# Two fused graph-attention layers: y kept in its PSUM bank for items 8 to 55, and rstd ahead of xt_lo on GpSimd

## The diff under test

For items 8 to 55 the O product goes into two PSUM banks in turn, ps_o and ps_xt. The sum that makes y is written back over the O product in the same bank, and squares and centred read it there instead of from SBUF. In these items centred waits for the squares (before: for the mean), and TensorE's O product waits for centred and the squares of the item two before it, the last user of its bank. On GpSimd the xt_lo of turned layer-1 items (those that come through xt_mid) is made after var_eps and rstd of the slot instead of before them.

```diff
+    IN_PLACE = range(8, 56)
...
         def o_bank(k):
 
+            if k in IN_PLACE:
+                return (ps_o, ps_xt)[k % 2]
             return ps_h if k == ITEMS - 1 else ps_o
+
+        def y_of(k, it):
+
+            return o_bank(k) if k in IN_PLACE else y[it.n2]
...
                 if later is not None and later.layer == 1 and not later.turned:
                     if k + 2 == POS[1, 0]:
                         pe.wait_ge(w_lo_done, 4)
+                    if k + 2 == UNTURNED[TURNED.start]:
+                        pe.wait_ge(centred_done, IN_PLACE.stop)
+                        pe.wait_ge(square_done, IN_PLACE.stop)
                     pe.wait_ge(mid_done, later.b + 1)
...
-                    wait_items(pe, y_done, before, lag=2 if k == ITEMS else 1)
+                    if IN_PLACE.start + 2 < k <= IN_PLACE.stop + 1:
+                        wait_items(pe, centred_done, before, lag=2)
+                        wait_items(pe, square_done, before, lag=2)
+                    else:
+                        wait_items(pe, y_done, before, lag=2 if k == ITEMS else 1)
                     product(o_bank(k - 1), pt_hi, pt_lo, v_hi[before.n2], v_lo[before.n2]).then_inc(o_psum, 1)
...
-                        last = nc.scalar.activation(square[old.n2][:, c, :], y[old.n2][:, c, :], ACT.Square,
+                        last = nc.scalar.activation(square[old.n2][:, c, :], y_of(k - 2, old)[:, c, :], ACT.Square,
...
-                wait_items(dve, mean_done, it)
+                wait_items(dve, square_done if k in IN_PLACE else mean_done, it)
                 for c in range(LC):
-                    last = nc.vector.scalar_tensor_tensor(centred[it.n2][:, c, :], y[it.n2][:, c, :],
+                    last = nc.vector.scalar_tensor_tensor(centred[it.n2][:, c, :], y_of(k, it)[:, c, :],
...
-                        last = nc.vector.scalar_tensor_tensor(y[old.n2][:, c, :], o_bank(k - 2)[:, c, :],
+                        last = nc.vector.scalar_tensor_tensor(y_of(k - 2, old)[:, c, :], o_bank(k - 2)[:, c, :],
...
-                if later is not None and (later.layer == 0 or later.turned):
+                if later is not None and later.layer == 0:
                     if k + 1 in UNTURNED:
                         wait_items(pool, xt_lo_done, later, lag=1)
                     low_half_of_x(later)
...
                     nc.gpsimd.tensor_tensor(rstd[old.n2][:], var_eps[old.n2][:], minus_half[:],
                                             ALU.pow).then_inc(rstd_done, 1)
+                if later is not None and later.turned and later.layer == 1:
+                    low_half_of_x(later)
```

## The computation

```python
Q = x @ Wq
K = x @ Wk
V = x @ Wv
sc = jnp.einsum('bld,bmd->blm', Q, K) * scale
mask = adj == 0
sc = jnp.where(mask, -jnp.inf, sc)
all_inf = jnp.all(mask, axis=-1, keepdims=True)
sc = jnp.where(all_inf, 0.0, sc)
w = jax.nn.softmax(sc, axis=-1)
out = jnp.einsum('blm,bmd->bld', w, V)
y = x + out @ Wo + bo
return layer_norm(y, gamma, beta)
```

## Baseline

| What | Value |
|---|---|
| median of 3 runs | 446.11 us (446.07 to 446.55) |
| time of the profiled execution | 445.82 us |
| its span in the trace | 443.7 us |
| TensorE matmul busy | 416.9 us (94%) |
| TensorE weight load busy | 366.8 us (83%) |
| VectorE busy | 397.9 us (90%) |
| ScalarE busy | 319.0 us (72%) |
| GpSimd busy | 313.3 us (71%) |

### One profiled run, no edit

How to read it: one execution, slowest core, us unless ns; L and a number is a source line. 1 busy time by engine, 2 the same in 40 slices (tenths; PEclk the granted TensorE clock), 3 DMA queues, 4 the chain that set the end, 5 groups by cost and what they waited for, 6 DMA issues and landing times.

```text
span 443.7 us, 9273 instructions
## 1 busy us (share of the span) xinstructions
PE 416.9 (94%) x2626; PEld 366.8 (83%) x2626; DVE 397.9 (90%) x1164; ACT 319.0 (72%) x963; POOL 313.3 (71%) x322
## 2 busy tenths in 40 slices
PE   7999999999999999999999999999999999999992
PEld 6898998888887888888888888888888788898891
DVE  1478898999999999999999999999999999998786
ACT  3577877877767777767777767777767776787683
POOL 2545668777778777778777788777788777877554
PEclk9999999999999999999999999999999999999999
DMA  8943115034442234442234442234442234220012
GB/s 270 318 151 116 47 49 167 26 122 141 143 131 84 93 119 141 142 131 92 85 124 135 142 133 89 91 123 132 142 139 92 86 129 125 72 73 24 2 39 80
DMA packets 55384, 50.37 MB, mean 114 GB/s; under 512 B 3136, under 2 KB 52032, under 8 KB 55360
## 3 DMA queue, kind: packets, MB, share of 16 engines
q1 hardware_dynamic: 55360, 50.08, 35.8%
HBM read 34.87 MB, written 15.20 MB: 113 GB/s over the span
## 4 chain that ended last, share of the span: by engine, by line
POOL 23%; DVE 22%; ACT 20%; issue 17%; PE 14%; DMA 1%; POOLq 1%; ACTq 1%; SPq 1%; DVEq 0%
POOL xt_lo L681 8%; DVE centred L559 7%; PE ps_sv L382 7%; ACT normal L500 6%; DVE mask L650 4%; POOL rstd L725 4%; ACT square L470 4%; ACT hc_hi L435 4%; POOL x_mid L705 3%; DVE hc_lo L539 3%; DVE ps_sv L585 3%; ACT xt_hi L451 2%; POOL var_eps L722 2%; PE ps_h L334 2%; PE ps_o L334 2%
## 5 line engine op out<-in xcount | busy, mean ns | idle before, releaser
L559 DVE SCALAR_TENSOR_TENSOR centred<-y,neg_mean,gamma 128x256 f32<-128x256 f32 x128 | 109.4, 894 | 0.1
L382 PE MATMUL ps_sv<-hc_hi,xt_lo 128*128 128x512 f32 x256 | 105.3, 411 | 0.1
L382 PE MATMUL ps_sv<-hc_hi,xt_hi 128*128 128x512 f32 x256 | 100.7, 394 | 0.0
L382 PE MATMUL ps_sv<-hc_lo,xt_hi 128*128 128x512 f32 x256 | 100.4, 392 | 0.0
L486 ACT ACTIVATE prob<-ps_sv,neg_max 128x256 f32<-128x256 f32 x128 | 60.5, 473 | 51.7 <-DVE neg_max L585 51.5
L500 ACT ACTIVATE normal<-centred,rstd 128x256 f32<-128x256 f32 x124 | 56.5, 504 | 50.4 <-POOL rstd L725 30.9
L334 PE MATMUL ps_h<-xt_hi,a_lo 128*128 128x256 f32 x252 | 74.0, 294 | 8.2 <-POOL xt_lo L681 7.4
L334 PE MATMUL ps_o<-v_hi,pt_lo 128*128 128x256 f32 x252 | 73.5, 292 | 7.0 <-DVE pt_lo L539 7.0
L334 PE MATMUL ps_h<-xt_lo,a_hi 128*128 128x256 f32 x252 | 71.2, 283 | 0.0
L334 PE MATMUL ps_h<-xt_hi,a_hi 128*128 128x256 f32 x252 | 71.2, 283 | 0.0
L334 PE MATMUL ps_o<-v_lo,pt_hi 128*128 128x256 f32 x252 | 71.2, 282 | 0.0
(11 more groups left out here) (80 smaller groups left out, 1031.8 us busy)
## 6 DMA issues: line engine op xcount, KB each, us to landing
xt_in<-in_x_t_dram SPq DMA_DIRECT2D x32, 256.0 KB, 3.5
adj_in<-in_adj_dram SPq DMA_DIRECT2D x32, 256.0 KB, 4.6
x_in<-in_x_dram SPq DMA_DIRECT2D x32, 256.0 KB, 4.5
out_dram<-x_out SPq DMA_DIRECT2D x30, 256.0 KB, 4.5
bounce<-blocks SPq DMA_DIRECT2D x26, 256.0 KB, 2.0
xt_mid<-bounce SPq DMA_DIRECT2D x26, 256.0 KB, 2.8
w_WqT<-in_L_WqT_dram SPq DMA_DIRECT2D x2, 256.0 KB, 4.2
w_WkT<-in_L_WkT_dram SPq DMA_DIRECT2D x2, 256.0 KB, 4.7
```

The source lines that it names most:

```text
L382: last = nc.tensor.matmul(ps_sv[it.n2][:, c, :, :], u[:, f, rows], w[:, f, :, :], start=(i == 0), stop=(i == len(terms) - 1))
L559: last = nc.vector.scalar_tensor_tensor(centred[it.n2][:, c, :], y[it.n2][:, c, :], neg_mean[it.n2][:, c:c + 1], gamma[it.layer][:], ALU.a ...
```

## Timing with the edit

The edit saved 5.1% of the run time.

The changed kernel took 423.4 us (median of 4 runs, 422.95 to 424.12) against 446.33 us before (4 runs, 446.07 to 446.82): a ratio of 0.949, 95% interval 0.947 to 0.951. The profiled execution took 422.95 us, its span is 420.8 us.

The account below looks back on a forecast made before the run. TensorE's weight-load waits, 29 us over 24 pairs, were taken to bound the gain. With xt_lo staying late, 0.4 to 0.7 us a pair gave about 13 us off, hence 433 us, range 423 to 441.

Parts of the forecast that it names:

- fall to 0.48 us twice: On VectorE, with y in PSUM: centred takes about 0.48 us twice, some 1 us less for each of 48 items.
- TensorE's wait for pt_lo: TensorE's weight loads: the 0.7 us wait for pt_lo should go, since VectorE and ScalarE come earlier.
- bounded by TensorE's waits: TensorE's weight loads wait 1.2 us in each pair of slots for pt_lo and xt_lo; 29 us over 24 pairs.
- The term that was mis-sized: On GpSimd, xt_lo behind var_eps and rstd stays late, so a pair gains only 0.4 to 0.7 us.
- the strongest way to slower: On GpSimd, xt_lo ends 0.7 us later while the squares don't come earlier: 455 us; chance of slower 0.05.

## Afterwards

### Why the prediction was right, and where its size was off

**The cause.** centred, the VectorE product of y less its mean with gamma, read two tiles in SBUF and was held up by GpSimd's work; with one input in PSUM it no longer is, and TensorE, which had been waiting for VectorE and for what follows from it, now runs almost without waiting. Before, one product of each item took about 0.48 us and the other about 1.5; in the changed kernel all 90 in the body took 472 to 481 ns. With y moved to PSUM and GpSimd's order left as it was, the kernel took 423.84 us, the whole gain. With gamma copied to PSUM and y left in SBUF the time fell from 446.43 to 424.93 us, so it is the number of SBUF inputs that counts, not y's bank. That it is GpSimd that holds them shows in the order of things, with rstd moved ahead of xt_lo (GpSimd's low half of the next layer-1 input) and nothing else. In every second pair of items xt_lo began 0.32 us before centred, with x_bias right behind it, and both products were held, 2.98 us for the two. In the other pairs centred began 0.45 us before xt_lo; its two products took 0.88 us, and xt_lo took 1.55 us instead of 1.29. The one that began first ran through. The Trainium skill's page "SBUF — State Buffer" says so in the section "Who interferes with whom": a VectorE instruction with two SBUF inputs contends with a GpSimd instruction that reads SBUF, and whichever comes second blocks; with at most one SBUF input (outside the two-port modes) it doesn't contend. The traces agree: 470 ns at the least, up to 1592 with two inputs in SBUF before, 481 at the most with one after, and with the order alone changed the later of the two was held each way. In the kernel before, which engine came first can't be read, since the two start within 20 to 60 ns of each other.

**What was foreseen and held.** centred was to fall to 0.48 us twice; it took 0.87 us for the two. TensorE's wait for pt_lo (VectorE's low half of the probabilities) was to go; no row of it is left. The gain was to be bounded by TensorE's waits, 1.2 us in each pair of slots (a layer-0 and a layer-1 item); the pair gained 1.10.

**The term that was mis-sized.** The prediction left about half of that bound standing, because GpSimd's xt_lo was to come behind var_eps and rstd and so stay late for TensorE; that put the gain at 0.4 to 0.7 us a pair, some 13 us. In the changed kernel TensorE waited for xt_lo once in 280 us, for 0.3 us. The mistake was to move xt_lo back against the squares and leave the squares nearly where they were. They start after VectorE's y and ScalarE's earlier work, and all of that came forward: counted from TensorE's transposes y began at -0.48 us instead of 1.20 and the squares at 1.17 us instead of 2.62, so that xt_lo began 1.08 us earlier in spite of the 0.9 us of work put in front of it (var_eps and rstd, 0.19 and 0.70 us there).

**The range held narrowly, and in part by luck.** The forecast was 433 us, with a range of 423 to 441. The median of 423.4 us lies 0.4 us inside its lower end, and two of the four runs, at 422.95, lie below it. The gain within the body was 25.5 us, near the bound of 29 and almost twice the 13 that were forecast; 2.2 us lost at the two ends of the body, of which the forecast had nothing, brought the time back into the range. Without them it would have been 421.2 us, an estimate.

**The floor was in the trace before.** Slots alternated between some 6.08 and 7.17 us there. The short one, in which TensorE waits for nothing, is the length that both have now (6.07 and 6.08). The difference, 1.09 us over 24 pairs, is 26 us; by the starts of the transposes the body gained 25.5. Of that 1.1 us was lost on entering the range of items with y in PSUM, and 1.1 behind it. The entry (from the transposes of item 7 to those of item 10) took 19.1 us before, 20.2 after, 20.3 with the order alone changed and 19.0 with y alone moved; the end (items 56 to 63) took 42.3 us before, 43.4 after and 42.1 with y alone moved. So both losses go with the new order where y still lies in SBUF. Behind the range, the first item outside it shows centred at 1041 and 1511 ns in the changed kernel, and at 472 and 611 with y alone moved; that this alone makes the loss there was not tried. Another 0.5 us of difference is there from the first transposes on, which begin between 20.2 and 20.8 us in the six profiles, and is none of the change.

**The second part of the change gave nothing in the total.** With y in PSUM and GpSimd's old order the kernel took 423.84 us against 423.4 with the new one, with ranges that overlap. Two effects cancel there: between the two ends (items 10 to 56) the new order took 279.8 us against 282.5, and at the ends it lost 2.4. The new order inside the range alone would then give some 421 us, an estimate that no run has tried. The new order without y in PSUM took 453.15, a loss of 6.7 us. The prediction had named a loss to 455 us from this move as the strongest way to slower, by an xt_lo that ends later while the squares don't come earlier. The size was near, and the late xt_lo is there: TensorE's weight loads waited for it 14.7 us instead of 11.1 (100 to 380 us), 1.2 at the longest instead of 0.5, and for pt_lo as long as before (14.8 and 14.9). What the prediction did not have is the pairs in which both products of centred are held; how the loss divides between the two isn't shown. The two O banks with y in SBUF took 453.82, which is the order's loss again.

**Busy shares.** TensorE's matmuls were busy 95% of a stretch of the body before (50.5 of 53.0 us) and 100% after (50.0 of 50.0), which looks like little room for a gain of 8% a pair. The weight loads show it better: 44.2 of 53.0 us, then 45.9 of 50.0, 83% and 92%. The Trainium skill's page "Perfetto Trace Analysis" gives this rule in "Identifying the Most-Contended Engine": to judge TensorE, not matmul busy time, but weight-load time over the window, or the share of peak FLOPs. The trace agrees: the weight-load share grew by a factor of 1.10, and a pair of slots went from 13.25 to 12.15 us, a factor of 1.09.

### What to carry to other kernels

Where one group's durations run from 470 to 1592 ns at one shape, the long ones include waiting that no idle time shows; look at what the neighbouring engine does in those moments. If a VectorE operation with two SBUF inputs runs beside GpSimd, put one input in PSUM, and a constant such as gamma will do as well as the data. To size such a gain, take the shortest slot of the engine that becomes the limit, and move every step ahead of it forward before deciding what stays late.

### What the runs showed of the hardware that was not expected

- GpSimd also held a VectorE operation with one tensor input: the mask (128x512, int32 to bf16, SBUF to SBUF) took 1098 ns at the median before, and 483 in the changed kernel (418 at the least), where it starts 1.1 us after the start of GpSimd's xt_lo and not 0.5. In both it ended some 0.29 us after that xt_lo. Whether it runs in one of the two-port modes no run shows. With y in PSUM and the old order it still took 1087, and the kernel was as fast: this time was off the path once TensorE set the pace.
- The hold goes both ways: with the order alone changed GpSimd's xt_lo took 1.55 us where centred began before it, against 1.29 where it began first, and x_bias took 1.77 us beside the held products, against 1.59 before.
- Writing y to PSUM instead of SBUF cost VectorE nearly nothing: 470 ns at the median for the sum into the bank ps_xt and 486 into ps_o, 474 before; the read of its accumulator grew from 79 to 139 and 141 ns. ScalarE's squares took 472 and 482 ns from the two banks, 501 from SBUF.
